# Two attention stages rebuilt as a pipeline of slots, with 64-row scores and weights split in 128 and 64 rows

**Trace summary.** How to read it: one execution, slowest core, us unless ns; L and a number is a source line. 1 busy time by engine, 2 the same in 40 slices (tenths; PEclk the granted TensorE clock), 3 DMA queues, 4 the chain that set the end, 5 groups by cost and what they waited for, 6 DMA issues and landing times. The chain is left out here.

```text
span 4243.1 us, 64462 instructions
## 1 busy us (share of the span) xinstructions
PE 3442.3 (81%) x24661; PEld 2372.2 (56%) x24661; DVE 1996.2 (47%) x5307; ACT 1327.5 (31%) x3547; POOL 552.9 (13%) x921
## 2 busy tenths in 40 slices
PE   6599999999999997588889888898958773267599
PEld 6366656565666654366567655666735552145366
DVE  1445555555545453544443445444344448433444
ACT  1143434444343433343531144442115301011111
POOL 0122222222222221000002100002100003121000
PEclk7799999999999997799979999998978875578699
DMA  3100000000000000400022210002110101111000
GB/s 127 55 20 17 28 27 28 27 19 15 23 28 27 27 19 13 122 14 21 1 62 61 75 32 18 17 1 62 40 50 1 29 23 52 47 51 54 23 17 25
DMA packets 75407, 148.24 MB, mean 35 GB/s; under 512 B 9061, under 2 KB 54267, under 8 KB 74119
## 3 DMA queue, kind: packets, MB, share of 16 engines
q1 hardware_dynamic: 68611, 131.46, 10.4%
q0 software_dynamic: 6512, 12.83, 0.9%
HBM read 124.31 MB, written 27.52 MB: 36 GB/s over the span
## 5 line engine op out<-in xcount | busy, mean ns | idle before, releaser
L1673 DVE TENSOR_REDUCE sa_nmax<-ps 108x12 f32<-108x1296 f32 (+1 forms) x132 | 193.2, 1464 | 127.2 <-PE ps L1287 127.2
L398 ACT ACTIVATE probs_large<-probs_large,nmax_large 108x108 f32<-108x108 f32 x528 | 196.2, 372 | 147.8 <-DVE nmax_large L461 147.8
L1699 DVE TENSOR_TENSOR sa_sum<-ps,sa_x 128x192 f32<-128x192 f32 x216 | 75.5, 350 | 349.7 <-PE ps L1369 224.1
L237 PE MATMUL ps<-inner_T_large,la_qkv 96*128 96x432 f32 (+1 forms) x576 | 217.8, 537 | 13.4 <-ACT la_m_experts L368 11.3
L1369 PE MATMUL ps<-sa_w,sa_hidden_T 128*128 128x192 f32 x1296 | 227.7, 329 | 0.0
L1369 PEld LDWEIGHTS ps<-sa_w,sa_hidden_T 128*128 128x128 f32 x1296 | 208.5, 190 | 3.8 <-issue 2.5
L1481 ACT ACTIVATE sa_x_T<-ps 128x256 f32<-128x256 f32 x216 | 76.4, 383 | 398.5 <-PE ps L1238 393.7
L1243 PE MATMUL ps<-sa_x_T,sa_qkv_a 128*128 128x384 f32 x432 | 171.5, 521 | 18.8 <-ACT sa_x_T L1481 18.2
L775 POOL DMA_INDIRECT la_m_block_rows_in<-la_normed_and_more,la_m_place_index x44 | 43.4, 986 | 1090.2 <-issue 565.8
L1596 POOL TENSOR_TENSOR sa_var_eps<-sa_meanvar,sa_power 128x1 f32<-128x1 f32 x216 | 47.3, 219 | 1038.2 <-DVE sa_meanvar L1704 1037.0
L1243 PE MATMUL ps<-sa_x_T,sa_w_a 128*128 128x384 f32 x432 | 170.3, 510 | 6.1 <-ACT sa_hidden_T L1519 5.6
(11 more groups left out here) (468 smaller groups left out, 7485.7 us busy)
## 6 DMA issues: line engine op xcount, KB each, us to landing
la_m_experts<-in_b_m SPq DMA_DIRECT2D x32, 576.0 KB
sa_w<-in_a_w SPq DMA_DIRECT2D x12, 576.0 KB, 3.7
la_qkv<-in_b_qkv SPq DMA_DIRECT2D x4, 1728.0 KB, 10.1
sa_qkv_a<-in_a_qkv_a SPq DMA_DIRECT2D x12, 480.0 KB
t_taps<-in_t_taps SPq DMA_DIRECT2D x1, 5103.0 KB
la_m_block_rows_in<-in_no_rows SPq DMA_DIRECT2D x2, 2462.5 KB, 17.7
f_experts<-in_f_w SPq DMA_DIRECT2D x8, 582.0 KB
sa_w_a<-in_a_w_a SPq DMA_DIRECT2D x12, 384.0 KB, 3.1
```

The costliest lines, as they stand in the source:

```text
L237: ins = pe.matmul(S.ps[0:hd.rows, (2 * c + keys) % 4, 0:cols], w[:, kc, c * hd.rows:(c + 1) * hd.rows], S.xt[:, kc, c0:c0 + cols], start=k ...
L398: ins = act.activation(tile, src, ACT.Exp, bias=S.nmax[:, s % 4, h:h + 1], scale=scale, accum_out=S.sums[:, s % 4, h:h + 1])
L1673: dve.tensor_reduce(out, S.ps[0:w, 0:LANES, 0:CHUNKS * w].rearrange("p j (c k) -> p j c k", c=CHUNKS), AX.X, ALU.max, negate=True).then_in ...
```

**Old kernel.**

| what | value |
|---|---|
| time, median of 3 runs | 4250.53 us (4231.73 to 4261.7) |
| the profiled execution's own time | 4244.94 us |
| its span | 4243.1 us |
| busy over the span: PE, DVE, ACT, POOL | 3442.3, 1996.2, 1327.5, 552.9 us |
| granted clock of TensorE over the span | 0.891 of full speed |
| small attention, 1300 to 1600 us: PE busy | 279.6 of 300 us, clock 0.97 to 1.00 |
| large attention, 1750 to 2200 us (most of layers 0 and 1): PE busy | 387.9 of 450 us, clock 0.86 to 1.00 |
| sharp attention, 3150 to 3375 us: PE busy | 187.1 of 225 us, clock 0.72 to 1.00 |
| feed-forward hidden matmuls (L515), three of the four layers | 77.0 us busy |

**Reference program.**

```python
# large: for each of 4 layers
h = t5_layer_norm(x, ln1)
q, k, v = h @ attn_q, h @ attn_k, h @ attn_v          # 192 -> 12 heads x 64
p = softmax(q @ k.T + relative_position_bias)         # within an image of 36 tokens
x = x + (p @ v) @ attn_o                              # 768 -> 192
z = t5_layer_norm(x, ln2)
x = x + relu(z @ ffn_wi) @ ffn_wo                     # 192 -> 768 -> 192
if layer in (1, 3):
    x = x + moe_ffn(z, gate_w, moe_w1, moe_w2)        # top 2 of 8, each 192 -> 768 -> 192
# sharp: one layer, x + W_out(softmax(8 * q @ k.T) @ v)
```

**Modification.** Both stages are rebuilt. A layer is three slots, one for each block. While a slot's block attends, TensorE also works for the slot before it (last tile's heads, projection, feed-forward part) and the slot after it (transposed rows, queries, keys, values). Two layers form one chain of six slots; the routing and the experts come after the chain. Banks 4 to 7 of PSUM form one ring for all products but the scores, which fill banks 0 to 3 with all 12 heads of a tile. Scores contract over a head's own 64 rows, so the keys' zeroed copies go. Weights that contract over 192 are split in 128 rows and 64 rows, and two 64-row remainders lie in the two halves of one tile. The softmax of a tile is one operation each for 12 heads: bias and maximum on VectorE, subtraction on GpSimd, exponential on ScalarE, sum and reciprocal on VectorE, weighting on GpSimd. All evictions go to ScalarE. The reciprocal root of the norms moves to GpSimd. The residual kept by the large stage goes out to DRAM and comes back, to make room.

```diff
-            for i in range(2):
-                c, k0 = hd.bank(u, i)
-                ins = pe.matmul(S.ps[0:TILE, 2 * (s % 2) + i, 0:w], S.qt[0:hd.rows + hd.mask_rows, c, lg * TILE:(lg + 1) * TILE],
-                                A.kb[:, c, lg, k0:k0 + w], start=True, stop=True)
+def head_at(h):
+    return 2 * (h % 2) + h // 2 // 3, h // 2 % 3
+def pe_wide_scores(pe, S, A, slot, i):
...
+    if u > 1:
+        pe.wait_ge(A.read, u - 1)
+    q, k = A.lanes("q", slot), A.lanes("k", slot)
+    for h in range(12):
+        r, (bank, place) = slice(h % 2 * HEAD, (h % 2 + 1) * HEAD), head_at(h)
+        ins = pe.matmul(S.ps[0:TILE, bank, place * TILE:(place + 1) * TILE], q[r, h // 2, cols], k[r, h // 2, cols],
+                        start=True, stop=True)
+    ins.then_inc(A.scored, 1)
+def pe_wide_two(pe, S, A, slot, names, a, b):
+    c0, n = slot.tiles[0] * TILE, slot.cols
+    for i, name in enumerate(names):
+        A.ring.room(pe, name)
+        pe.matmul(S.ps[:, A.ring.bank(name), 0:n], a[:, i * ROWS:(i + 1) * ROWS], A.L.xt[:, 0, c0:c0 + n], start=True, stop=False)
+    for i, name in enumerate(names):
+        half = slice(i * REST, (i + 1) * REST)
+        pe.matmul(S.ps[:, A.ring.bank(name), 0:n], b[half, :], A.L.xt[half, 1, c0:c0 + n], start=False,
+                  stop=True).then_inc(A.ring.full_of(name), 1)
+def pe_wide_rows(pe, S, A, slot, kind):
...
+        pe.transpose(S.ps[:, bank, 0:TILE], A.src[:, g, 0:ROWS], S.ident[0:TILE, 0:TILE])
+        pe.transpose(S.ps[0:REST, bank, TILE:2 * TILE], A.src[:, g, ROWS:DIM], S.ident[0:TILE, 0:TILE])
+        pe.matmul(S.ps[REST:ROWS, bank, TILE:2 * TILE], A.src[:, g, ROWS:DIM], S.ident[0:TILE, 0:TILE], start=True,
+                  stop=True).then_inc(A.ring.full_of(name), 1)
+def pe_wide_slot(pe, S, A, c):
+    p, nx, last = c.prev, c.next, c.n - 1
+    pe_wide_scores(pe, S, A, c, 0)
+    if nx:
+        pe_wide_rows(pe, S, A, nx, "x")
+    if p:
+        pe_wide_turn(pe, S, A, p, p.n - 1)
+    if nx:
+        pe_wide_queries_keys(pe, S, A, nx, (0, 1))
+    if p:
+        pe_wide_weigh(pe, S, A, p, p.n - 1)
+    if nx:
+        pe_wide_queries_keys(pe, S, A, nx, (2, 3))
+    pe_wide_scores(pe, S, A, c, 1)
+    if p:
+        pe_wide_project(pe, S, A, p, (0, 1))
+    pe_wide_turn(pe, S, A, c, 0)
...
+    pe_wide_weigh(pe, S, A, c, 0)
+    if nx:
+        pe_wide_queries_keys(pe, S, A, nx, (4,))
+    pe_wide_scores(pe, S, A, c, 2)
...
+    if p and A.ff:
+        pe_wide_rows(pe, S, A, p, "z")
+        pe_wide_hidden(pe, S, A, p, (0,))
+    pe_wide_turn(pe, S, A, c, 1)
...
+def pool_wide_softmax(pool, A, slot, i, weigh):
+    u = slot.unit(i)
+    heads = A.L.p[u % 2].rearrange("p (h t) -> p h t", t=TILE)
+    if not weigh:
+        pool.wait_ge(A.maxed, u)
+        col = A.max[:, u % 2, :].unsqueeze(2).to_broadcast([TILE, 12, TILE])
+        pool.tensor_tensor(heads, heads, col, ALU.subtract).then_inc(A.lessened, 1)
+        return
+    pool.wait_ge(A.summed, u)
+    col = A.sums[:, u % 2, :].unsqueeze(2).to_broadcast([TILE, 12, TILE])
+    pool.tensor_tensor(heads, heads, col, ALU.mult).then_inc(A.weighed, 1)
+def act_wide_exp(act, A, slot, i):
+    u = slot.unit(i)
+    act.wait_ge(A.lessened, u)
+    act.activation(A.L.p[u % 2], A.L.p[u % 2], ACT.Exp).then_inc(A.exped, 1)
+def dve_wide_max(dve, S, A, slot, i):
+    u = slot.unit(i)
+    p, w = A.L.p[u % 2], 3 * TILE
+    dve.wait_ge(A.scored, u)
+    dve.scalar_tensor_tensor(p.rearrange("p (b n) -> p b n", b=4), S.ps[0:TILE, 0:4, 0:w], A.scale, A.bias,
+                             ALU.mult, ALU.add).then_inc(A.read, 1)
+    dve.wait_ge(A.read, u)
+    dve.tensor_reduce(A.max[:, u % 2, :], p.rearrange("p (h t) -> p h t", t=TILE), AX.X, ALU.max).then_inc(A.maxed, 1)
+def dve_wide_sums(dve, own, A, slot, i):
+    u = slot.unit(i)
+    sums = A.sums[:, u % 2, :]
+    dve.wait_ge(A.exped, u)
+    dve.tensor_reduce(sums, A.L.p[u % 2].rearrange("p (h t) -> p h t", t=TILE), AX.X, ALU.add).then_inc(own.sem, own.up())
+    dve.wait_ge(own.sem, own.n)
+    dve.reciprocal(sums, sums).then_inc(A.summed, 1)
@@ stage_large_attention, tensor
-            for t in range(layers):
-                odd, m = t % 2, t // 2
-                pe_attention(pe, S, A, t, normed, (A.x_ready, t, TILES))
-                if not odd:
-                    pe_turned_ff(pe, S, A, F, t, normed)
-                    continue
...
-                pe_router(pe, S, R, E, gate)
-                pe_hidden(pe, S, F, t, 0)
...
+            for m in range(pairs):
+                slots = layer_slots(2 * m) + layer_slots(2 * m + 1)
+                end = slots[-1]
+                pe_wide_start(pe, S, A, slots[0])
+                for c in slots:
+                    pe_wide_slot(pe, S, A, c)
+                pe_wide_end(pe, S, A, end)
+                pe_wide_rows(pe, S, A, end, "z")
...
+                pe_wide_router(pe, S, R, E, gate)
+                pe_wide_hidden(pe, S, A, end, (0, 1, 2))
+                pe_wide_outputs(pe, S, A, end, (0, 1, 2))
...
+                pe_blocks(pe, S, P, m, ahead.w, packed)
```

More of the change, by code:

```diff
@@ L219, in act_transposed @@
                        ACT.Copy).then_inc(out.sem, 1)
[L222 to L239, removed]
@@ new lines, with __init__, unit, wide_slots @@
+PAIRS_OF_HEADS, HEAD = 6, 64
+def head_at(h):
+    return 2 * (h % 2) + h // 2 // 3, h // 2 % 3
+class Slot:
+    def __init__(self, s, t, b):
+        self.s, self.t, self.b, self.tiles, self.n = s, t, b, BLOCKS[b], len(BLOCKS[b])
+        self.cols = self.n * TILE
+        self.part = s % 2
+        self.prev = self.next = None
+    def unit(self, i):
+        return self.t * TILES + self.tiles[i] + 1
+def wide_slots(layers, per_chain):
+    slots = [Slot(3 * t + b, t, b) for t in range(layers) for b in range(3)]
+    for a, c in zip(slots, slots[1:]):
+        if c.t // per_chain == a.t // per_chain:
+            a.next, c.prev = c, a
+    return slots
@@ new lines, in wide_places, with these, queries_keys, values @@
+def wide_places(slots, ff):
+    out = []
+    def these(slot, kind, items):
+        if slot is not None:
+            out.extend((slot.s, f"{kind}{i}") for i in items)
+    def queries_keys(slot, chunks):
+        if slot is not None:
+            out.extend((slot.s, f"{k}{c}") for c in chunks for k in "qk")
+    def values(slot):
+        if slot is not None:
+            out.extend((slot.s, f"v{i}{half}") for i in range(slot.n) for half in "ab")
+    def tail(p, turned=False):
+        these(p, "z", range(p.n))
+        these(p, "h", range(FCH))
+        these(p, "f", range(p.n))
+    for c in slots:
+        p, nx, last = c.prev, c.next, c.n - 1
+        if p is None:
+            these(c, "x", range(c.n))
+            queries_keys(c, range(PAIRS_OF_HEADS))
+            values(c)
+        these(nx, "x", range(nx.n) if nx else ())
+        if p:
+            these(p, "t", [f"{p.n - 1}{k}" for k in "abc"])
+        queries_keys(nx, (0, 1))
+        if p:
+            these(p, "o", [f"{p.n - 1}{k}" for k in "ab"])
+        queries_keys(nx, (2, 3))
+        these(p, "y", (0, 1))
+        these(c, "t", ["0a", "0b", "0c"])
+        these(p, "y", range(2, p.n) if p else ())
+        these(c, "o", ["0a", "0b"])
+        queries_keys(nx, (4, 5))
+        if ff and p:
+            these(p, "z", range(p.n))
+            these(p, "h", (0, 1))
+        these(c, "t", ["1a", "1b", "1c"])
+        if ff:
+            these(p, "h", (2, 3))
+        these(c, "o", ["1a", "1b"])
+        if ff:
+            these(p, "h", (4, 5))
+            these(p, "f", (0, 1))
+        if last > 2:
+            these(c, "t", ["2a", "2b", "2c"])
+        if ff:
+            these(p, "f", range(2, p.n) if p else ())
+        if last > 2:
+            these(c, "o", ["2a", "2b"])
+        values(nx)
+        if nx is None:
+            these(c, "t", [f"{last}{k}" for k in "abc"])
+            these(c, "o", [f"{last}{k}" for k in "ab"])
+            these(c, "y", range(c.n))
+            if ff:
+                these(c, "z", range(c.n))
+                these(c, "h", range(FCH))
+                these(c, "f", range(c.n))
+    return out
@@ new lines, in pe_wide_turn @@
+def pe_wide_turn(pe, S, A, slot, i):
+    u = slot.unit(i)
+    pe.wait_ge(A.weighed, u)
+    for part, letter in enumerate("abc"):
+        name = slot.s, f"t{i}{letter}"
+        A.ring.room(pe, name)
+        for j in range(4):
+            bank, place = head_at(4 * part + j)
+            at = (3 * bank + place) * TILE
+            ins = pe.transpose(S.ps[0:TILE, A.ring.bank(name), j * TILE:(j + 1) * TILE], A.L.p[u % 2][:, at:at + TILE],
+                               S.ident[0:TILE, 0:TILE])
+        ins.then_inc(A.ring.full_of(name), 1)
@@ new lines, in pe_wide_project @@
+def pe_wide_project(pe, S, A, slot, units):
+    ot = A.lanes("o", slot)
+    for i in units:
+        name = slot.s, f"y{i}"
+        if i == 0:
+            pe.wait_ge(A.o_in, 16 * (slot.t + 1))
+        A.ring.emptied(pe, (slot.s, f"o{i}b"))
```

(144 more changed lines are left out.)

851 lines of the change are left out of this document (391 added, 460 removed).

**Outcome.** Change in run time: -4.4%.

The changed kernel takes 4062.54 us (median of 4 runs, 4061.49 to 4065.63) against 4245.75 us in the same session: a ratio of 0.9564 with a 95% interval of 0.9541 to 0.9588, so 183 us less. The forecast was 4150 us, between 4090 and 4210. The direction was right; the gain was 1.8 times the 101 us of the sum.

A forecast was written before the change was run, and what follows sets the result against it. TensorE was taken to bound the kernel, but not tightly. Work shed in large (131) and sharp attention (30) plus idling (30), less routing (70) and last slots (20), made 101 us off: 4150 us expected, between 4090 and 4210.

The forecast's parts named there:

- denser slots should also remove about 30 us of idling: TensorE in the softmax's waits: a predecessor's and a successor's matmuls fill them, about 30 us less idling.
- 20 us given back in the last slot of each chain: Last slot of each chain: a tile's softmax of about 14 us does not fit under TensorE's work, 20 us back.
- 86% busy beside the 93% of the small attention: TensorE's busy share before: 86% of a stretch of large attention, 93% in the small; it bounds, but not tightly.
- The 4310 us named as the way to a slower kernel: GpSimd's serial softmax sets every slot at 20 us or more for a tile, with bare routing 4310 us; slower: chance 0.06.
- 3.2 us for each of GpSimd's two operations and 14 us for a tile's softmax: GpSimd's subtraction and weighting over 1296 columns: about 3.2 us each; one tile's softmax lasts about 14 us.
- 131 us less for large attention: TensorE's work in large attention: 131 us shed.
- where 50 were forecast: Scores on TensorE: 528 wide instructions become 1056 narrow ones with overlapping halves of rows, 50 us less than 134.0 us.
- where 70 were forecast: Queries, keys and values: a split product costs 0.79 of two full ones, which saves 70 us.
- where 21 were forecast: Hidden layer: split products save about 21 us.
- The third transpose of each tile was put at 10 us: TensorE's transposes: the third one of each tile costs about 10 us.
- Sharp attention was forecast at 30 us less: Sharp attention, one layer without hidden layer: TensorE sheds 30 us of work.
- the routing was forecast to lie bare for 35 us in each pair: Routing in the two layers with experts: it loses most of the hidden layer's cover, 35 us, twice, on the path: 70 us.

**Why the prediction was right on the side and wrong on the size.**

The main cause: the slots keep TensorE fed and near its full clock (0.97 in the chains of large attention, 0.92 and 0.93 before), and there the cheaper products pay. With the slots and the softmax of 12 heads, but scores and products still over 128 rows, the kernel was 1.9% faster than before (ratio 0.9808, 82 us); both uses of the array's halves inside the slots, for the scores and for the 64-row remainders, were worth 104 us more. Together they make about the 183 us. With 64-row scores in the kernel before, without slots, it was 1.1% slower (ratio 1.0109); the split products were not tried without slots. With the changed kernel's slots run one after the other, nothing else changed, it took 4474 us (one run), 411 us more.

The step that failed is the one on idle time, "denser slots should also remove about 30 us of idling", with 20 us given back in the last slot of each chain: a net of 10 us. The chains of large attention lost 84 us of idle time (81.4 and 71.9 us before, 34.5 and 34.4 us after), the last slots included, where TensorE idles 10.0 us in each chain in waits of up to 3.0 us. With the routing the forecast had 60 us more idle time in all, and the trace shows 22 us less; this difference is as large as the miss of 82 us, and the work came out close to the forecast (155 us less, where 161 were forecast). The trace of before had the term in it:

```profile
PE ps L298 <- ACT la_m_experts L404: 50.2, 50, 2.4
```

TensorE's turned probabilities (L298) waited 50.2 us, in 50 waits, in the first pair alone for ScalarE, which evicts a unit only after the four exponentials of a later one with their sums (1.49 us), and these wait in turn for VectorE's maximum, up to 1.28 us. The change takes 12 heads in one exponential of 1.29 us, and puts other products between the scores and the turned probabilities. The forecast set 86% busy beside the 93% of the small attention. Seven points of the 972 us of the two chains are 68 us (an estimate), and the sum took 30 us without a reason for so few; even 68 us would have been short.

The 4310 us named as the way to a slower kernel, that GpSimd's serial softmax sets the pace of every slot, did not come about inside the slots. It is what the kernel does without them: with the slots one after the other it took 4474 us, and TensorE waited up to 8.2 us for one tile. The forecast had 3.2 us for each of GpSimd's two operations and 14 us for a tile's softmax; they take 2.35 us and about 11 us (1790.66 to 1801.68 us).

The work on TensorE was forecast at 131 us less for large attention and came out at 127.5 us (935.6 to 808.1 us busy). That agreement is in part luck, as it came from other parts. Scores gave 75 us (134.0 to 59.2) where 50 were forecast: the price was taken from the weighted values at 80 ns an instruction, but those came in groups of 8, and in groups of 24 the scores cost 56 ns and the weighted values 58 ns. Groups of 12 heads, together with the higher clock, also took 23 us off the weighted values and 21 us off the turned probabilities, which were not in the sum. Queries, keys and values gave 37 us (333.3 to 296.2) where 70 were forecast: for two products of 432 columns the two passes take 2.58 us against 2.96 us, a factor of 0.87 and not 0.79. The forecast took as its full pass the 128-row one of the small attention, which stands next to a half-array pass as in the changed kernel; the kernel before, with 96 + 96 rows one after the other, had a cheaper full pass. The trace prices this: the four instructions of a first pass take 1.65 us between half-array groups and 1.45 us between whole-array ones, so each change between the two costs about 0.1 us (the rows stand in the last section). The hidden layer gave 8 us for four layers (106.6 to 99.0), where 21 were forecast. With the second pass of these split products over all 128 rows the changed kernel took 62 us more, or 51 us by the ratios. The third transpose of each tile was put at 10 us and cost 33: all transposed rows of the large stage went from 33.2 to 66.3 us busy.

Sharp attention was forecast at 30 us less and lost 39 us, 33 of them busy time.

With most of the hidden layer moved into the slots, the routing was forecast to lie bare for 35 us in each pair, and that held to the microsecond: idle time behind the router rose by 35.0 and 34.7 us, while the stretch itself grew by only 3.0 and 1.0 us, since the feed-forward work that filled it now lies in the chain. In the changed kernel TensorE waits 37.1 us for the scattered rows:

```profile
2160.74 0.33 PE L485 MATMUL ps<-la_m_tokens_of_row,la_m_place_consts 108*108 108x8 f32 x2
2198.18 0.42 PE L507 MATMUL ps<-identity,la_m_experts 128*96 128x128 f32 x1 [37.11 <-DMA la_m_experts<-la_m_block_rows_in]
```

The prediction also left the clock out of its sum. It named the dips to 0.86, but priced all work by rows as if the clock would stay. The clock rose from 0.92 and 0.93 to 0.97 in the chains, and fell from 0.88 and 0.85 to 0.61 behind the router. That the 64-row scores make the kernel slower when they stand alone could not be read from a sum of durations.

**What to carry to other kernels.**

Ask of a cheaper matmul what TensorE will do in the time it saves: if it waits, nothing is saved, and the granted clock may fall for the other matmuls too. Here 64-row scores between waits brought it to 0.50, four transposes took 0.94 us for 0.55, and the kernel got 1.1% slower. Fill the waits first with independent work (here the neighbours' products), then make the work cheaper; in that order both parts paid here. Moving work into a pipeline bares whatever it used to cover, here 35 us of routing for each pair, and this can be priced in advance from the trace: what is left to do in the stretch, against the chain of waits that crosses it.

**What the runs showed of the hardware.**

In the kernel before with only its scores changed to 64 rows, TensorE was granted its lower level of 1.2 GHz (0.50) in a stretch where it was busy for 10.67 of 12 us, between waits of 0.66 us. The kernel before, busy for 8.67 of 12 us with waits of up to 1.30 us, was granted 1.00 (2.4 GHz) in the same place. The busy share by itself thus doesn't tell the level, and at 1.2 GHz it is itself raised by the longer matmuls. With each 64-row score matmul issued twice, TensorE was busy for 8.66 of 12 us, and the level there was 1.00 again.

A change between matmuls over the whole array and matmuls over a half of it costs TensorE about 0.1 us. The same first pass of a split product, 4 instructions of 128 rows and 432 columns at full clock, takes 1.65 us to the next group's start in the changed kernel, where the groups on both sides use half of the rows, and 1.45 us when the second pass of each split product goes over all 128 rows too:

```profile
1766.07 1.72 PE L1612 MATMUL ps<-inner_T_large,la_w_qk 128*128 128x432 f32 x4
1767.72 1.00 PE L1615 MATMUL ps<-inner_T_large,la_w_qk 64*128 64x432 f32 x4
```

```profile
1762.76 1.61 PE L1612 MATMUL ps<-inner_T_large,la_w_qk 128*128 128x432 f32 x4
1764.21 1.61 PE L1615 MATMUL ps<-inner_T_large,la_w_qk 128*128 128x432 f32 x4
```

With a half-array group on one side only it takes 1.55 us (1775.81 to 1777.36, in the same run as the second pair of rows). The 96-row passes before, 32 in a row in 11.70 us, take 0.37 us each, as the 128-row ones do without a change (0.36 us). The Trainium skill, "TensorEngine Tiling (Array Packing)", Key Properties, says that a change of tiling mode drains TensorE. The trace fits that: it shows the 0.1 us, though not the draining itself.

Small half-array groups are dear accordingly, and whole-array ones are not. From start to start at full clock, 8 weighted values take 0.52 us (65 ns each) and 24 take 1.26 us (53 ns each), both between whole-array groups; 4 transposes between whole-array groups take 0.37 us and 12 take 1.12 us, 93 ns each either way.

One of VectorE's operations stands still behind GpSimd's operations on 1296 columns. It has 192 columns and two inputs in SBUF. In the kernel before it takes 415 ns (L145, median of 26); in the changed kernel (L2015) its median over the first chain is 418 ns, its mean over the stage 845 ns and its longest 2511 ns. In seven places of the first chain two of them together take 2.77 us, from just before one of GpSimd's weightings begins to just behind its end. In this place the eviction that TensorE's next product waits for comes after them:

```profile
1965.53 2.77 DVE L2015 SCALAR_TENSOR_TENSOR la_normed_and_more<-inner_images,rstd_large,la_gains 108x192 f32<-108x192 f32 x2
1965.69 2.40 POOL L1928 TENSOR_TENSOR la_m_experts<-la_m_experts,la_sums 108x1296 f32<-108x1296 f32 x1 [1.12 <-DVE la_sums L1987]
1968.22 0.34 DVE L1995 TENSOR_TENSOR inner_images<-ps,inner_images 108x192 f32<-108x192 f32 x1
1968.62 0.99 PE L1612 MATMUL ps<-inner_T_large,la_w_qk 128*128 128x432 f32 x2 [1.53 <-DVE inner_images L1995]
```

The Trainium skill, "Advanced Engine Details and Errata", VectorE Performance Modes, says that VectorE's second SBUF port is shared with GpSimd, and that GpSimd's instructions and VectorE's two-port ones block each other. The trace fits that for this operation, which has two inputs in SBUF, though no run shows in which mode it runs. TensorE's waits for that eviction (L1995), 11.7 us in the first chain, hold what is left of this in the time, beside VectorE's other work; no run took them apart.
